# Two transformer layers on one core: the down projection's weights are dequantised by VectorE in layer 0's attention instead of by GpSimd in layer 1's

## The diff under test

GpSimd's search waves lose the pieces of decoding, and all 32 are alike. VectorE decodes one 128x512 chunk of the down weights in each of the first 14 units of layer 0's attention, in 21 steps; one step stands behind each of the first 21 row maxima of the unit, with a drain ahead of it. The polynomial is rearranged for scalar_tensor_tensor, which multiplies and adds in one instruction. The sync engine loads the codes and scales and stores the result with two buffers each.

```diff
+DOWN_STEPS = 21
...
-        def dequantise_down(pool, b, c, k, part):
...
             with pool.Fori(0, WAVES // 2) as t:
                 for k in range(2):
-                    load_down(pool, dw, c, k)
-                    wave(c * 2 + k, k, c)
-                    for part in (6, 7):
-                        dequantise_down(pool, dw, c, k, part)
+                    wave(t * 2 + k, k)
...
             for u in range(UNITS):
+                if 1 <= u <= MC:
+                    store_down(u - 1)
+                    if u + 1 < MC:
+                        load_down(u + 1)
...
+            def down_step(n, c, k):
+                ...
+                v.drain()
+                if n == 0:
+                    v.wait_ge(sem(f"down_in{k}"), (c - k + 2) * 24)
+                    ts(mag, b["wq", k][:, :], 1.0, -7.5, ALU.mult, ALU.add)
+                elif n == 1:
+                    ts(upper, mag, 0.0, None, ALU.is_ge)
+                elif n == 2:
+                    stt(mag, mag, -1.0, mag, ALU.mult, ALU.max)
+                elif n == 3:
+                    ts(mag, mag, -4.0, None, ALU.add)
+                elif n == 4:
+                    ts(above, mag, both[0], None, ALU.mult)
+                elif n < 11:
+                    stt(above, above, both[n - 4], mag, ALU.add, ALU.mult)
+                elif n == 11:
+                    stt(above, above, both[7], upper, ALU.add, ALU.mult)
+                elif n == 12:
+                    ts(below, mag, lower[0], None, ALU.mult)
+                elif n < 19:
+                    stt(below, below, lower[n - 12], mag, ALU.add, ALU.mult)
+                elif n == 19:
+                    stt(below, below, lower[7], above, ALU.add, ALU.add)
+                else:
+                    v.wait_ge(sem(f"down_out{k}"), ONE_DMA + (c - k) * 8)
+                    dve.tensor_tensor(b["wres", k][:, :], below, b["wam", k][:, :], ALU.mult).then_inc(sem("down_made"), 1)
...
                         for n in CHUNKS_AT[s]:
                             largest(n, u + 1)
+                            if down and n < DOWN_STEPS:
+                                down_step(n, u, k % 2)
```

More of the change, by code:

```diff
@@ L406, in project_vector, with op, op2 @@
             over_tiles(v, body)
[L409 to L436, removed]
-        def dequantise(eng, e, q, am, res, sign, mag, acc):
[L439 to L442, removed]
+        def dequantise(eng, e, q, am, res, sign, mag, acc):
+            def op(*a):
+                e.tensor_scalar(*a)
+                eng.drain()
+            def op2(*a):
+                e.tensor_tensor(*a)
+                eng.drain()
+            op(mag, q, 1.0, -7.5, ALU.mult, ALU.add)
+            op(sign, mag, 2.0, 1.0, ALU.mult, ALU.mult)
+            op(sign, sign, 1.0, -1.0, ALU.min, ALU.max)
+            op2(mag, mag, sign, ALU.mult)
+            op(mag, mag, 1.0, -4.0, ALU.mult, ALU.add)
+            for y, co in ((acc, poly[0]), (res, poly[1])):
+                op(y, mag, co[0], co[1], ALU.mult, ALU.add)
+                for c in co[2:]:
+                    op2(y, y, mag, ALU.mult)
+                    op(y, y, 1.0, c, ALU.mult, ALU.add)
+            op2(acc, acc, sign, ALU.mult)
+            op2(res, res, acc, ALU.add)
+            op2(res, res, am, ALU.mult)
         def dequantise_gate_up(pool, b):
@@ L849, in bracket, with pair_gpsimd @@
             eng.drain()
[L851 to L858, removed]
-        def dequantise_down(pool, b, c, k, part):
[L862 to L877, removed]
+        def pair_gpsimd(pool, b):
             g = nc.gpsimd
@@ L889, in pair_gpsimd, with wave @@
             pool.drain()
-            def wave(w, k, c):
+            def wave(w, k):
                 for r in range(2):
@@ L921, in wave @@
                             pool.sem_inc(sem("t4_ready_1"), 1)
-                        if c is not None:
-                            dequantise_down(pool, dw, c, k, rnd * 2 + r)
-            with pool.Fori(0, MC) as c:
+            with pool.Fori(0, WAVES // 2) as t:
                 for k in range(2):
-                    load_down(pool, dw, c, k)
-                    wave(c * 2 + k, k, c)
-                    for part in (6, 7):
-                        dequantise_down(pool, dw, c, k, part)
-            for w in range(2 * MC, WAVES):
-                wave(w, w % 2, None)
-            pool.wait_ge(sem("dw_moved"), 64 * 2 * MC)
+                    wave(t * 2 + k, k)
         def pair_vector(v, b):
@@ L1173, in group_buffers @@
             b["ones"] = sb(c, "gones", [P, P], BF16)
+            for k in range(2):
+                b["wq", k] = sb(c, f"wq{k}", [P, D], I32)
+                b["wam", k] = sb(c, f"wam{k}", [P, D])
+                b["wres", k] = sb(c, f"wres{k}", [P, D])
+            for n in ("mag", "above", "below"):
+                b[n] = sb(c, f"w_{n}", [P, D])
+            b["upper"] = sb(c, "w_upper", [P, D])
             return b
@@ L1219, in spread_max, with load_down, store_down @@
                                   b["turned", half][3 * h:3 * h + 3, :]).then_inc(sem(f"nm_in{half}{k}_0"), 16)
+            def load_down(c):
+                k = c % 2
+                if c >= 2:
+                    eng.wait_ge(sem("down_made"), c - 1)
+                eng.dma_start(b["wq", k][:, :], down_q[c * P:(c + 1) * P, :]).then_inc(sem(f"down_in{k}"), 16)
+                for h in range(2):
+                    eng.dma_start(b["wam", k][64 * h:64 * h + 64, :],
+                                  down_am[2 * c + h:2 * c + h + 1, :].to_broadcast([64, D])).then_inc(sem(f"down_in{k}"), 16)
+            def store_down(c):
+                k = c % 2
+                eng.wait_ge(sem("down_made"), c + 1)
+                eng.dma_start(wd_d[c], b["wres", k][:, :]).then_inc(sem(f"down_out{k}"), 16)
             def store(u):
@@ L1224, in store @@
                 eng.dma_start(o_d[0][u].rearrange("(c p) d -> p c d", p=P), b["O", k][:, :, :]).then_inc(sem(f"o_out{k}_0"), 16)
-            credit_dma(eng, "o_out0_0", "o_out1_0")
+            credit_dma(eng, "o_out0_0", "o_out1_0", "down_out0", "down_out1")
             eng.wait_ge(sem("att_consts_0"), 1)
@@ L1234, in group_sync @@
                 load(u)
+            for c in range(2):
+                load_down(c)
             for u in range(UNITS):
+                if 1 <= u <= MC:
+                    store_down(u - 1)
+                    if u + 1 < MC:
+                        load_down(u + 1)
                 if u + 1 < UNITS:
@@ L1245, in group_sync @@
                 eng.wait_ge(sem(f"o_out{k}_0"), ONE_DMA + 16 * UNITS // 2)
+                eng.wait_ge(sem(f"down_out{k}"), ONE_DMA + 16 * MC // 2)
         def group_tensor(pe, b):
@@ L1445, in normalise @@
                                   ALU.mult).then_inc(sem("o_normal_0"), 1)
+            def down_step(n, c, k):
+                mag, above, below, upper = (b[name][:, :] for name in ("mag", "above", "below", "upper"))
+                ts, stt = dve.tensor_scalar, dve.scalar_tensor_tensor
+                both = [2 * co for co in poly[0]]
+                lower = [p1 - p0 for p0, p1 in zip(*poly)]
+                v.drain()
[23 more added lines that the diff above has]
+                    dve.tensor_tensor(b["wres", k][:, :], below, b["wam", k][:, :], ALU.mult).then_inc(sem("down_made"), 1)
             def unit(u, k, left):
+                down = not isinstance(u, int) or u < MC
                 for s in range(1, NSTEP + 1):
@@ L1643, in kernel_program @@
         layers = [(wqkv0, wo0), (wqkv1, wo1)]
-        dw = {"q": sb(ctx, "dw_q", [P, D // 2], I32), "token": sb(ctx, "dw_token", [P, 1])}
-        for n in ("am", "res", "sign", "mag", "acc"):
-            dw[n] = sb(ctx, f"dw_{n}", [P, D // 2])
         dq, bufs = {}, {}
@@ L1741, in _ @@
             dequantise_gate_up(pool, dq)
-            nc.gpsimd.memset(dw["token"][:, :], 0.0)
-            pool.drain()
             pool.wait_ge(sem("phase_ended"), 4 * (POOL_JOINS - 1))
-            pair_gpsimd(pool, bufs["pair"], dw)
+            pair_gpsimd(pool, bufs["pair"])
             for n in range(POOL_JOINS, 9):
```

## What the kernel has to compute

```python
def reference(x, ...):
    xn = layernorm(x)                       # layer 0
    x = x + attention0(xn) + lora_ffn(xn)   # 32 heads, 8 KV heads, head size 16, causal softmax
    xn = layernorm(x)                       # layer 1
    x = x + top128_attention(xn) + nf4_ffn(xn)
    return x

def nf4_ffn(x):                             # M = 1792, HD = 512
    Wg = dequant_nf4(gate_q, gate_absmax, (M, HD))
    Wu = dequant_nf4(up_q, up_absmax, (M, HD))
    Wd = dequant_nf4(down_q, down_absmax, (HD, M))
    return (silu(x @ Wg.T) * (x @ Wu.T)) @ Wd.T

def dequant_nf4(q, absmax, shape):          # q in 0..15, one absmax for 64 values
    w = NF4_CODE[q].reshape(-1, 64) * absmax[:, None]
    return w.reshape(shape)
```

## The kernel as it stood

| what | value |
|---|---|
| median of 3 runs | 4588.36 us (4582.69 to 4590.51) |
| profiled execution, its own time | 4580.85 us |
| its span in the profile | 4579.3 us |
| TensorE (PE) busy | 3419.8 us, 75% |
| VectorE (DVE) busy | 2668.8 us, 58% |
| ScalarE (ACT) busy | 2388.2 us, 52% |
| GpSimd (POOL) busy | 2638.9 us, 58% |
| chain that ended last | POOLq 29%, PE 18%, issue 17%, POOL 8% |

### Its profile

One profiled execution on the slowest core, in us unless ns is written; L12 is line 12 of the kernel. 1 busy time (PEld: TensorE's weight loads), 2 busy tenths in 40 slices (PEclk: granted clock), 3 DMA queues, 4 the chain that ended last, 5 costly groups with the idle time before them and its releaser, 6 DMA issues.

```text
span 4579.3 us, 79769 instructions
## 1 busy us (share of the span) xinstructions
PE 3419.8 (75%) x19988; PEld 1490.5 (33%) x20176; DVE 2668.8 (58%) x6837; ACT 2388.2 (52%) x5488; POOL 2638.9 (58%) x5492
## 2 busy tenths in 40 slices
PE   6869898999652566666666666656676777899998
PEld 3433333333331222222222222323232333344443
DVE  4656666662554777677777777777777885000001
ACT  0104444443117778787877787878787883000000
POOL 7777777777826767676767676767667441000000
PEclk8879998999776667676767676767676776999999
DMA  2234323212230000000000101010101000300003
GB/s 81 67 74 63 51 54 57 49 40 69 75 84 17 18 18 21 19 20 20 18 23 14 26 14 26 14 26 15 26 14 24 11 12 4 124 1 9 0 0 82
DMA packets 298101, 158.22 MB, mean 35 GB/s; under 512 B 236208, under 2 KB 257712, under 8 KB 297552
## 3 DMA queue, kind: packets, MB, share of 16 engines
q1 hardware_dynamic: 285904, 119.24, 12.2%
q0 software_dynamic: 11648, 33.05, 2.5%
HBM read 105.79 MB, written 45.61 MB: 33 GB/s over the span
## 4 chain that ended last, share of the span: by engine, by line
POOLq 29%; PE 18%; issue 17%; POOL 8%; DVE 2%; DMA 1%; DVEq 1%; SPq 0%; ACT 0%; ACTq 0%
PE banks L1607 8%; POOLq L415 7%; POOLq L845 6%; POOLq L411 5%; PE banks L1615 4%; PE banks L259 2%; PE banks L1543 2%; POOL pmove L828 2%; POOLq L829 1%; POOLq L902 1%; POOL pgap L838 1%; POOLq L835 1%; POOL pflag L825 1%; POOLq L837 1%; POOLq L847 1%
## 5 line engine op out<-in xcount | busy, mean ns | idle before, releaser
L763 ACT ACTIVATE junk<-S,probe 128x256 bf16<-128x256 f32 (+6 forms) x1568 | 1279.0, 820 | 318.6 <-POOLq L908 255.7
L633 PE MATMUL banks<-K,Q 128*128 128x512 bf16 (+3 forms) x1377 | 527.0, 426 | 418.0 <-DVE S L943 220.4
L700 PE MATMUL banks<-PT,V 128*32 128x128 f32 x4608 | 334.2, 338 | 299.2 <-ACT PT L772 269.6
L1371 ACT ACTIVATE gPT<-banks 128x1024 f32<-128x1024 f32 x320 | 299.4, 936 | 312.6 <-PE banks L1289 194.7
L772 ACT ACTIVATE PT<-banks 128x512 f32<-128x512 f32 (+1 forms) x640 | 347.8, 544 | 144.2 <-PE banks L684 135.0
L982 DVE TENSOR_SCALAR_CACHE_REDUCE y<-S,probe 128x256 bf16<-128x256 f32 (+6 forms) x448 | 393.6, 879 | 47.3 <-issue 0.2
L943 DVE TENSOR_SCALAR_CACHE_REDUCE S<-banks 128x640 f32<-128x640 f32 (+7 forms) x512 | 379.9, 749 | 57.5 <-PE banks L636 56.0
L990 DVE MAX8 top<-banks 128x8 f32<-128x256 f32 (+6 forms) x448 | 371.5, 829 | 44.7 <-PE banks L639 25.3
L1607 PE MATMUL banks<-ffn_x,w_gu 128*128 128x512 f32 x896 | 386.7, 594 | 12.6 <-DMA w_gu<-gate_up_weights 12.6
L1414 DVE TENSOR_REDUCE gmax<-banks 128x1 f32<-128x512 f32 (+3 forms) x432 | 279.7, 668 | 158.0 <-PE banks L1260 92.6
L633 PEld LDWEIGHTS banks<-K,Q 128*128 128x128 bf16 x1472 | 142.2, 110 | 648.9 <-DVE S L943 365.1
(11 more groups left out here) (217 smaller groups left out, 6775.0 us busy)
## 6 DMA issues: line engine op xcount, KB each, us to landing
gQ<-qkT SPq DMA_DIRECT2D x128, 128.0 KB, 4.2
Q<-qkT SPq DMA_DIRECT2D x256, 64.0 KB, 2.1
qkT<-parts SPq DMA_DIRECT2D x96, 160.0 KB, 2.4
o<-attended SPq DMA_DIRECT2D x32, 256.0 KB, 3.4
K<-qkT SPq DMA_DIRECT2D x256, 32.0 KB, 2.0
gate_up_weights<-dq_res POOLq DMA_DIRECT2D x32, 224.0 KB, 2.4
w_gu<-gate_up_weights SPq DMA_DIRECT2D x14, 512.0 KB, 8.9
xin<-in_x SPq DMA_DIRECT2D x16, 256.0 KB, 2.8
```

Source lines behind the costliest of these rows:

```text
L633: mm = nc.tensor.matmul(ps[:, lo:hi], b["Q", k][:, r, j * P:(j + 1) * P], b["K", k][:, lo:hi], start=True, stop=not (diagonal or lacking i ...
L700: mm = nc.tensor.matmul(PAIR_OT[32 * g:32 * g + 32, :], b["V", k % 2][:, c, :], b["PT", slot(s)][:, r, at:at + P], start=(c == 0), stop=(c ...
L763: nc.scalar.activation(b["junk", (m + k) % 2][:, 0:width(j)], b["S", k % 2][:, r, x:x + width(j)], ACT.Sign, bias=b["probe", k % 2][:, r, ...
L1371: nc.scalar.activation(b["PT", slot(s)][:, :, 0:wide], score_banks(s).rearrange("p a (h q) -> p (a h) q", h=2)[:, :, 0:wide], ACT.Exp).the ...
```

## Measured

The edit hardly moved the run time (-0.43%).

The changed kernel takes 4562.44 us (median of 5 runs, 4559.36 to 4566.86) against 4582.69 us before (5 runs, 4578.47 to 4590.51). The ratio is 0.9957 with a 95% interval of 0.9939 to 0.9975: faster by 20 us, or 0.4%.

A forecast was written before the change was run, and what follows sets the result against it. GpSimd's search waves were taken to pace layer 1's attention, and VectorE's maxima to hold up TensorE in part of layer 0's units. The sum was 4588 - 250 + 217 = 4555 us, range 4470 to 4640.

The forecast's parts named there:

- saving in layer 1's attention: Layer 1's attention: 28 loaded search waves fall from 76.9 to 68.0 us, giving back about 250 us, all on the path.
- price in layer 0's attention: Layer 0's attention: 21 new VectorE steps cost 15 to 16 us per unit, about 217 us over 14 units.
- the half of a unit where VectorE is already nearly full: Layer 0's attention, first 21 of 38 chunks: lasts some 20 us, with VectorE already busy about 16.
- A step was sized at 0.74 to 0.83 us: Layer 0's units: five steps of 0.74 and sixteen of 0.83 are 17 us, plus some 0.1 us of drain each: 19.
- 4 us of idle time: Loaded half of a layer 0 unit: at most 4 us of VectorE's idle time takes up new steps.
- The rest of the unit: Layer 0's unit after the steps: no growth was counted, and idle time there was said not to help.
- 14 x 15.5: Layer 0's attention: each of 14 decoding units grows by 15 to 16 us, about 217 us together.
- The strongest way to a slower kernel: Layer 0's units: more GpSimd contention and a lower TensorE clock add 21 us each, 294 us, ending at 4632; slower overall 0.34.

## Looking back

### Why the prediction was right, and which of its terms were off

The prediction was 4555 us in a range of 4470 to 4640, and 4562.44 was measured. It made the sum of a saving in layer 1's attention and a price in layer 0's attention, 33 us to the good. Both were placed rightly, but the price was 48 us too low. The saving was 14 us larger than forecast, layer 1's projection gave 20.5 us that the sum did not have, and the other stages 1; so 20 us were left of the 33. That the total came within 8 us is in good part luck: three misses nearly cancel, and the kernel before itself came out at 4582.69 us and not at the 4588 that the sum starts from.

**The main cause of the outcome.** Taking the decoding off GpSimd shortens layer 1's attention by 264 us (2512.6 to 2248.6), and putting it on VectorE lengthens layer 0's by 265 us (760.1 to 1025.3). With 20 of VectorE's 21 steps left out, the kernel took 4334.93 us and kept 257 us of the saving: the saving is real, and the steps in layer 0 take it back. The 20 us that remain are the shorter projection of layer 1, beside which GpSimd no longer decodes the gate and up weights (231.0 to 210.5).

**The saving, 250 us forecast, 264 measured.** It was read off the kernel before itself. Layer 1's attention runs in 32 waves, of which the last four carry no decoding: 68.0 us against 76.9 for a loaded wave. Afterwards a wave takes 67.5 us on average. The third to the 28th wave saved 223 us, 8.6 each, close to the 8.9 of the forecast; the first two saved 42, because without decoding they take only 51.7 and 55.4 us, and the excess comes from there. A comparison that the kernel already holds was worth more here than GpSimd's busy share; only the difference between the two kinds of wave lies on the path.

**The price, 217 us forecast, 265 measured.** Layer 0's attention runs in 16 units, and in each of the first 14 VectorE decodes one chunk of the down weights in 21 steps, one behind each of the first 21 row maxima of 38. The prediction said that the new steps stand in the half of a unit where VectorE is already nearly full, so that little idle time takes them up. That is what happened: from the first row maximum of a unit to the 22nd the mean of 13 units went from 24.1 to 38.6 us. The steps moved to places spread over the whole unit brought the kernel to 4414.64 us. Term by term:

- A step was sized at 0.74 to 0.83 us and 0.1 of drain, 19 us a unit. Steps measured 1.00 us, 21.1 us a unit, and about 0.1 us each between them makes 23: 4 too little. With GpSimd's gate and up decoding cut from 34 instructions to one for each tile, the steps took 0.69 and 0.43 us, 13.2 us a unit: 8 us of the 21 are waiting for GpSimd. The mis-sized term is the step with two operands in SBUF: 0.83 us forecast, 1.10 measured, 16 of them in a unit; the five others took 0.70 against 0.74. The rows used for the estimate came from other instructions, in an earlier stage.
- 4 us of idle time were to take up new work. The 23 us of steps lengthened that half by 14.5, so it was some 8 us. The half was sized at 20 us and lasts 24. This miss of 4 cancels the one before: a half was to grow by 15.5 us and grew by 14.5, so the price went wrong elsewhere, in the next two points.
- The rest of the unit, without a step in it, was to stay as it was; its lengthening was put at nothing. It went from 22.2 to 24.8 us, 34 us over the 13 units, while the granted clock of TensorE fell from 0.94 to 0.79 between 700 and 960 us. After the change the two rests in which the clock stayed at 1.00 took 21.5 and 21.9 us, and the three with 0.75 to 0.76 took 26.8. So the 2.6 us go with the clock; no run changes the clock alone.
- The sum over the units was forecast as 14 x 15.5. It was 13 x 17.1 = 222 us, and the first unit that decodes, forecast at 15.5 like the others, grew by 36 us (47.0 to 83.2), 18.5 of which VectorE waited for the first load of scales. That load stands in the queue behind the loads of four units. The two units without steps added 7 us.

**What was left out.** Layer 1's projection became 20.5 us shorter. Before, GpSimd decoded gate and up weights beside it until 1293.8 us; now layer 0 lasts so long that this work is over first. With 20 of the 21 steps left out, layer 0's attention was short again, and the projection took 230.2 us, as before the change. With GpSimd's gate and up decoding cut to one instruction for each tile it took 209.6 us, although it began 159 us earlier than after the change. So the lengthening itself paid back a part of its price.

**The other side.** The strongest way to a slower kernel was named as more contention and a lower clock, with a unit growing by 21 us. Both came, a unit grew by 17.1, and what kept the kernel the faster one were two gains that were not forecast, 14 us more in layer 1's attention and 20.5 in its projection.

### What to carry to other kernels

When work moves from one engine to another, price it in both stages: what comes out is read best from the same kernel's iterations that don't carry it, what goes in from the idle time of just that stretch of the loop where the instructions stand. Spread such fillers over the whole iteration, also where no other engine waits for this one: the same 21 steps cost 265 us in one half of a unit and 119 when spread (layer 0's attention 1025.3 and 879.1 us against 760.1 without them). How much of that is idle time put to use and how much the higher granted clock was not separated. For VectorE work beside a busy GpSimd, take durations with and without it.

### What the runs showed of the hardware that was not expected

VectorE and GpSimd stop each other in whole instructions. A scalar_tensor_tensor of 128x512 floats with both operands in SBUF took 0.69 us when it started first and 1.55 us when it started 0.12 us after a GpSimd tensor_tensor of 1.13 us; a tensor_scalar of that shape took 0.43 us with GpSimd quiet, and up to 1.34 beside it. GpSimd lost less by it: the median of its tensor_tensor was 1.132 us before and after, but the mean between 450 and 1000 us went from 1.14 to 1.20, that of its tensor_scalar from 0.57 to 0.66, and its last gate and up tile was stored at 1335.6 us instead of 1293.8. In the second polynomial the two engines fall into step, so that in one unit six steps in a row take 1.55 us, and the mean of that group is 1.22 against 0.98 in the first. The Trainium skill, page "SBUF — State Buffer", section "Who interferes with whom", says that a VectorE instruction with two SBUF inputs contends with a GpSimd instruction that reads SBUF, and that whichever comes second to the shared ports blocks fully. This trace agrees: in the 149 cases in which such a step started while a GpSimd tensor_tensor was running, it ended 0.54 to 0.55 us after that instruction, whether 0.21 or 1.08 us of it had been left. So the step waits for the end of the other one and does not merely run at a slower rate. The row maxima from PSUM kept their 0.69 us.

The granted clock differed between three forms of the same stage, from 450 to 1000 us: 0.95 before the change, with TensorE busy for 505 of 550 us; 0.78 after it, with 453, when TensorE waited for VectorE in one half of every unit; and 0.92 with the steps spread and TensorE busy for 458. These are means over a stretch in which the clock is now at one, now at the other of its two levels, 2.4 and 1.2 GHz.
